# Interaction tower: layer-2 sums for two blocks side by side, a padded last layer, and gathered rows ordered on ScalarE

### What is the reference?

```python
e = jnp.stack([tbl_0[ids[:, 0]], ..., tbl_31[ids[:, 31]]], axis=1)      # (2048, 32, 16)
x0 = xk = e
for W in (W0, W1, W2):                                                  # (32, 32 or 64, 64)
    xk = jax.nn.relu(jnp.einsum('bmd,bhd,mhk->bkd', x0, xk, W))
    outs.append(jnp.sum(xk, axis=2))                                    # (2048, 64) each
z = jnp.concatenate(outs, axis=1)
h = jnp.concatenate([z, dense_ctx], axis=1)                             # 192 + 16 columns
h = jnp.maximum(h @ W_top1 + b_top1, 0.0)                               # 512
h = jnp.maximum(h @ W_top2 + b_top2, 0.0)                               # 256
y = h @ W_top3                                                          # 1
```

### What was edited?

- Layer 2's sums over the dims are made for two blocks in one go: an even block writes rows 0 to 63 of `top_ps`, an odd one rows 64 to 127. The last two blocks stay single. For the odd blocks the weights of the first dense layer get a third plane in which the dense columns stand first.
- The small matmuls follow a new table, `WORK`: the sums and the dense layers of two blocks stand in consecutive units, and ScalarE copies each result out in the unit after.
- The last dense layer's weights are padded with zeros from 1 to 64 columns.
- From step 3 on ScalarE copies the gathered rows into the order `emb_by_dim`, and VectorE transposes from there, one product later in the unit than before.
- `zp` has 3 slots in place of 4, the gather's scratch 4096 bytes in place of 8192, and `top_z` is split in two tiles.

```diff
+def small_work():
+    work = {(2, 2 * c, 1): ("fold01", c) for c in range(BLOCKS)}
+    for q in range(BLOCKS // 2 - 1):
+        t = 4 * q + 4
+        places = [(2, t, 0), (1, t + 2, 0), (1, t + 2, 1), (2, t + 1, 0), (2, t + 1, 1), (1, t + 3, 0), (1, t + 3, 1)]
+        work.update(zip(places, [("fold2", q)] + [(kind, c) for c in (2 * q, 2 * q + 1) for kind in ("h1", "h2", "y")]))
+    work[2, STEPS - 2, 0] = ("fold2", BLOCKS // 2 - 1)
+    work[2, STEPS - 1, 0], work[2, STEPS - 1, 1] = ("h1", BLOCKS - 2), ("h2", BLOCKS - 2)
+    return work
...
-        wt3 = sb("wt3", [P, TOP2 // P, 1])
+        wt3 = sb("wt3", [P, TOP2 // P, HID])
...
+        emb_by_dim = sb("emb_by_dim", [P, DLOW, GATHERS, DHIGH])
...
+        def layer2_blocks(q):
+            if q < BLOCKS // 2 - 1:
+                return [2 * q, 2 * q + 1]
+            return [BLOCKS - 2] if q == BLOCKS // 2 - 1 else [BLOCKS - 1]
+
+        def half_rows(c):
+            return slice(c % 2 * HID, c % 2 * HID + HID)
...
             def transpose(s):
-                dve.wait_ge(gathered[s % EMBS], 16 * GATHERS * (s // EMBS + 1))
+                if s < FIRST_STEPS:
+                    dve.wait_ge(gathered[s % EMBS], 16 * GATHERS * (s // EMBS + 1))
+                    places = emb[s % EMBS][:, :, :].rearrange("p f (h d) -> p d (f h)", h=DHIGH)
+                else:
+                    dve.wait_ge(emb_ordered, s - FIRST_STEPS + 1)
+                    places = emb_by_dim[:, :, :, :].rearrange("p d f h -> p d (f h)")
...
                 nc.vector.transpose(out=x0t[s % X0TS][:, :].rearrange("p (d b) -> p d b", d=DLOW),
-                                    in_=emb[s % EMBS][:, :, :].rearrange("p f (h d) -> p d (f h)", h=DHIGH)
-                                    ).then_inc(x0t_ready, 1)
+                                    in_=places).then_inc(x0t_ready, 1)
...
-                    if (layer, g) == (2, 0) and i == (2 if s == 0 else 1) and s + 3 < STEPS:
+                    if (layer, g) == (2, 0) and i == 2 and s + 3 < STEPS:
                         transpose(s + 3)
...
+            def order(s):
+                act.wait_ge(gathered[s % EMBS], 16 * GATHERS * (s // EMBS + 1))
+                act.wait_ge(x0t_ready, s)
+                nc.scalar.activation(emb_by_dim[:, :, :, :],
+                                     emb[s % EMBS][:, :, :].rearrange("p f (h d) -> p d f h", h=DHIGH), ACT.Copy
+                                     ).then_inc(emb_ordered, 1)
...
                     fill(n + 1)
+                if (layer, g) == (2, 0) and s + FIRST_STEPS < STEPS:
+                    order(s + FIRST_STEPS)
...
+                if n > 0 and UNITS[n - 1] in WORK:
+                    kind, which = WORK[UNITS[n - 1]]
...
-                dims = DLOW if c == BLOCKS - 1 else DLOW // 2
+                dims = DLOW if blocks == [BLOCKS - 1] else DLOW // 2
                 for d in range(dims):
-                    ins = nc.tensor.matmul(top_ps[0:HID, 2, :], fold[:, :], block_columns(2, c, d),
-                                           start=d == 0, stop=d == dims - 1)
+                    for c in blocks:
+                        ins = nc.tensor.matmul(top_ps[half_rows(c), 2, :], fold[:, :], block_columns(2, c, d),
+                                               start=d == 0, stop=d == dims - 1)
...
-                    ins = nc.tensor.matmul(top_ps[0:1, 0, :], wt3[:, u, :], top_h2[:, u, :],
+                    ins = nc.tensor.matmul(top_ps[0:HID, 0, :], wt3[:, u, :], top_h2[:, u, :],
```

More of the change, by code:

```diff
@@ L152 @@
 READERS = {(s, j): tile_readers(s, j) for s in range(STEPS) for j in range(ROT)}
-def top_order():
[L157 to L165, removed]
+def small_work():
[7 more added lines that the diff above has]
+    return work
+WORK = small_work()
+def top_order():
+    last = [("y", BLOCKS - 2), ("fold2", BLOCKS // 2), ("h1", BLOCKS - 1), ("h2", BLOCKS - 1), ("y", BLOCKS - 1)]
+    return [WORK[key] for key in UNITS if key in WORK] + last
 TURN = {key: n for n, key in enumerate(top_order())}
@@ L196, in build @@
         wk = [sb("w1_sb", [P, HALVES * ROT, HID]), sb("w2_sb", [P, HALVES * ROT, HID])]
-        wt1 = sb("wt1", [P, 2, TOP1])
+        wt1 = sb("wt1", [P, 3, TOP1])
         wt2 = sb("wt2", [P, TOP1 // P, TOP2])
-        wt3 = sb("wt3", [P, TOP2 // P, 1])
+        wt3 = sb("wt3", [P, TOP2 // P, HID])
         bt1 = sb("bt1", [P, TOP1 // P])
@@ L214, in build @@
         xs = [sb(f"x{n + 1}_sb", [P, STEPS_PER_BLOCK, BANK]) for n in range(3)]
-        xsum = [sb(f"x{n + 1}_sum", [P, STEPS_PER_BLOCK * ROWS_HI, RUN // 2]) for n in range(3)]
+        xsum = [sb(f"x{n + 1}_sum", [P, 1 if n < 2 else 2, STEPS_PER_BLOCK * ROWS_HI, RUN // 2]) for n in range(3)]
         zv = sb("zv", [P, RING, 2, STEP])
-        zp = sb("zp", [P, POOL_RING, 2, STEP])
-        top_z = [sb("top_z_even", [P, 2, BLOCK]), sb("top_z_odd", [P, 2, BLOCK])]
+        zp = sb("zp", [P, 3, STEP])
+        top_z01 = [sb(f"top_z01_{n}", [P, BLOCK]) for n in range(3)]
+        top_z2d = [sb("top_z2d_even", [REST + DIM, BLOCK]), sb("top_z2d_odd", [P, BLOCK])]
         top_h1 = sb("top_h1", [P, TOP1 // P, BLOCK])
@@ L234, in build @@
         gathered = [sem(f"gathered{n}") for n in range(EMBS)]
+        emb_ordered = sem("emb_ordered")
         x0t_ready, sq_ready = sem("x0t_ready"), sem("sq_ready")
@@ L246, in build @@
         top_written, top_read = sem("top_written"), sem("top_read")
-        y_ready, out_written = sem("y_ready"), sem("out_written")
+        zeroed, out_written = sem("zeroed"), sem("out_written")
         block = ctx.enter_context(nc.Block())
+        def layer2_blocks(q):
[4 more added lines that the diff above has]
+            return slice(c % 2 * HID, c % 2 * HID + HID)
         def loads(c):
@@ L265, in load_dense @@
             def load_dense(c):
-                sp.dma_start(top_z[c % 2][REST:REST + DIM, 1, :], dense_t[:, c * BLOCK:(c + 1) * BLOCK]
+                first = 0 if c % 2 else REST
+                sp.dma_start(top_z2d[c % 2][first:first + DIM, :], dense_t[:, c * BLOCK:(c + 1) * BLOCK]
                              ).then_inc(dense_in[c % 2], 16)
@@ L304, in _ @@
                              (wt2[:, :, :], w_top2.rearrange("(t p) n -> p t n", p=P)),
-                             (wt3[:, 0, :], w_top3[0:P, :]), (wt3[:, 1, :], w_top3[P:2 * P, :]),
+                             (wt3[:, 0, 0:1], w_top3[0:P, :]), (wt3[:, 1, 0:1], w_top3[P:2 * P, :]),
                              (bt1[:, :], b_top1), (bt2[:, :], b_top2)):
@@ L308, in _ @@
             load_dense(0)
+            sp.wait_ge(zeroed, 1)
+            sp.dma_start(wt1[0:DIM, 2, :], w_top1[Z_COLS:Z_COLS + DIM, :]).then_inc(w_in, 16)
+            sp.dma_start(wt1[HID:P, 2, :], w_top1[P:Z_COLS, :]).then_inc(w_in, 16)
+            load_dense(1)
             write_scratch(0, [0])
@@ L325, in _ @@
                         load_rot(t + 3, j)
-                if t % 2 == 1 and t + 1 < STEPS:
-                    c = (t + 1) // 2
-                    if c >= 2:
+                if t % 4 == 2 and t > 2:
+                    for c in (t // 2 - 1, t // 2):
                         sp.wait_ge(top_written, TURN["h1", c - 2] + 1)
-                    load_dense(c)
+                        load_dense(c)
             sp.wait_ge(out_written, 16 * BLOCKS)
@@ L338, in gather @@
                     if s >= EMBS:
-                        pool.wait_ge(x0t_ready, s - EMBS + 1)
+                        pool.wait_ge(x0t_ready, min(s - EMBS, FIRST_STEPS - 1) + 1)
+                    if s >= EMBS + FIRST_STEPS:
+                        pool.wait_ge(emb_ordered, s - EMBS - FIRST_STEPS + 1)
                 nc.gpsimd.indirect_dma_start(emb[s % EMBS][:, i, :], None, tables,
@@ L353, in product @@
                     pool.wait_ge(zp_used, n + 1 - POOL_RING)
-                nc.gpsimd.tensor_tensor(out=zp[:, n % POOL_RING, 0:tiles, :],
+                nc.gpsimd.tensor_tensor(out=zp[:, 2 * g:2 * g + tiles, :],
                                         in0=rot[s % SETS][:, first:first + tiles, :],
@@ L361, in add_halves @@
                 pool.wait_ge(evacuated, GROUP[layer, 2 * c + 1] + 1)
-                if c > 0:
-                    pool.wait_ge(top_written, TURN["fold2" if layer == 2 else "fold01", c - 1] + 1)
+                if layer < 2 and c > 0:
+                    pool.wait_ge(top_written, TURN["fold01", c - 1] + 1)
+                if layer == 2 and c > 1:
+                    pool.wait_ge(top_written, TURN["fold2", c // 2 - 1] + 1)
                 pattern = [[STEPS_PER_BLOCK * BANK, P], [RUN, STEPS_PER_BLOCK * ROWS_HI], [1, RUN // 2]]
-                nc.gpsimd.tensor_tensor(out=xsum[layer][:, :, :], in0=bass.AP(xs[layer], 0, pattern),
+                nc.gpsimd.tensor_tensor(out=xsum[layer][:, c % 2 if layer == 2 else 0, :, :], in0=bass.AP(xs[layer], 0, pattern),
                                         in1=bass.AP(xs[layer], RUN // 2, pattern), op=ALU.add
@@ L425, in transpose @@
```

(76 more changed lines are left out.)

### What did one profiled run look like?

The page is one execution under the profiler, slowest core; times in us unless marked ns, Lnnn a source line. Parts: engine busy times, 40 slices in busy tenths (PEclk is TensorE's granted clock), DMA queues, the critical chain, the costliest instruction groups (busy, mean ns, idle before and its releaser), DMA issues.

```text
span 1171.1 us, 17388 instructions
## 1 busy us (share of the span) xinstructions
PE 1127.2 (96%) x6884; PEld 557.0 (48%) x6884; DVE 1104.5 (94%) x567; ACT 268.1 (23%) x464; POOL 945.5 (81%) x691
## 2 busy tenths in 40 slices
PE   1789999999999999999999999999999999999998
PEld 0233344363544636455464645546364453635445
DVE  0799999999999999999999999999999999999993
ACT  0012222222222222222222222222213222222211
POOL 7788888888888888888888888888888888884440
PEclk9999999999999999999999999999999999999999
DMA  3687656667665667756566775656776565676230
GB/s 104 236 268 254 200 182 204 205 224 247 218 209 152 208 210 242 247 191 193 171 214 222 247 242 170 200 174 213 240 247 213 144 207 203 227 246 210 70 73 1
DMA packets 106929, 231.99 MB, mean 198 GB/s; under 512 B 20096, under 2 KB 37776, under 8 KB 106848
## 3 DMA queue, kind: packets, MB, share of 16 engines
q1 hardware_dynamic: 53952, 160.70, 38.2%
q10 hardware_dynamic: 36512, 65.95, 20.0%
q0 software_dynamic: 16384, 4.23, 3.4%
HBM read 156.87 MB, written 8.40 MB: 141 GB/s over the span
## 4 chain that ended last, share of the span: by engine, by line
PE 87%; DVE 5%; POOL 4%; issue 2%; DMA 1%; ACT 0%; ACTq 0%; SPq 0%; DVEq 0%; POOLq 0%
PE acc L590 78%; DVE zv L414 5%; POOL emb L340 2%; PE top_ps L705 2%; PE acc L639 1%; PE top_ps L692 1%; PE top_ps L695 1%; POOL zp L354 1%; PE top_ps L679 1%; PE top_ps L666 1%; PE top_ps L713 1%; DMA rot<-x_rows 0%; ACT x_sb L498 0%; DMA emb<-tables,idx 0%; DMA x_rows<-x0t 0%
## 5 line engine op out<-in xcount | busy, mean ns | idle before, releaser
L414 DVE TENSOR_TENSOR zv<-x_ps,rot 128x2048 f32<-128x2048 f32 (+1 forms) x532 | 1087.9, 2115 | 23.3 <-PE acc L590 8.5
L590 PE MATMUL acc<-zv,w_sb 128*64 128x512 f32 x3412 | 788.3, 593 | 8.0 <-DVE zv L414 7.3
L340 POOL DMA_INDIRECT emb<-tables,idx x512 | 487.6, 952 | 140.7 <-issue 132.9
L590 PEld LDWEIGHTS acc<-zv,w_sb 128*64 128x64 f32 x3412 | 316.9, 137 | 376.3 <-issue 252.9
L354 POOL TENSOR_TENSOR zp<-rot,x_rep 128x1024 f32<-128x1024 f32 x125 | 398.6, 3189 | 39.7 <-DMA x_rep<-x_sb 25.5
L463 ACT ACTIVATE x_ps<-x_rep 128x1024 f32<-128x1024 f32 x125 | 129.0, 1032 | 339.6 <-DMA x_rep<-x_sb 175.0
L590 PE MATMUL acc<-zp,w_sb 128*64 128x512 f32 x684 | 174.8, 593 | 0.5 <-POOL zp L354 0.4
L498 ACT ACTIVATE x_sb<-acc 128x256 f32<-128x256 f32 (+1 forms) x128 | 59.4, 490 | 341.4 <-PE acc L590 341.0
L590 PE MATMUL acc<-zv,w 128*64 128x256 f32 x1024 | 119.9, 387 | 2.9 <-DVE zv L414 2.9
L590 PEld LDWEIGHTS acc<-zp,w_sb 128*64 128x64 f32 x684 | 63.4, 137 | 84.5 <-issue 63.1
L590 PEld LDWEIGHTS acc<-zv,w 128*64 128x64 f32 x1024 | 71.2, 138 | 49.8 <-DVE zv L414 10.8
(11 more groups left out here) (35 smaller groups left out, 206.2 us busy)
## 6 DMA issues: line engine op xcount, KB each, us to landing
rot<-x_rows SPq DMA_DIRECT2D x256, 512.0 KB, 8.8
x_rep<-x_sb ACTq DMA_DIRECT2D x250, 256.0 KB
quad<-x_rows SPq DMA_DIRECT2D x30, 512.0 KB, 4.0
emb<-tables,idx POOLq DMA_INDIRECT x512
x_rows<-x0t SPq DMA_DIRECT2D x122, 64.0 KB
w_sb<-w SPq DMA_DIRECT2D x2, 512.0 KB, 4.8
wt<-w_top SPq DMA_DIRECT2D x1, 512.0 KB, 6.4
x_rows<-x0t ACTq DMA_DIRECT2D x6, 64.0 KB
```

The lines of the kernel that those rows point to most:

```text
L340: nc.gpsimd.indirect_dma_start(emb[s % EMBS][:, i, :], None, tables, bass.IndirectOffsetOnAxis(ap=idx[:, s, i:i + 1], axis=0)).then_inc(ga ...
L414: nc.vector.tensor_tensor(out=zv[:, n % RING, 0:tiles, :], in0=bass.AP(x_ps[slot(unit)], 0, [[STEP, P], [0, tiles], [1, STEP]]), in1=rot[s ...
L590: ins = nc.tensor.matmul(acc[bank][HID * ab:HID * ab + HID, 0:width], weights, z[:, ab * BANK + n * width:ab * BANK + (n + 1) * width], st ...
```

### How fast was the old version?

| | |
|---|---|
| time, median of 3 (lowest to highest) | 1173.69 us (1173.04 to 1175.54) |
| the profiled execution: its own time / its span | 1172.86 / 1171.1 us |
| TensorE (PE) busy | 1127.2 us (96%) |
| VectorE (DVE) busy | 1104.5 us (94%) |
| GpSimd (POOL) busy | 945.5 us (81%) |
| ScalarE (ACT) busy | 268.1 us (23%) |
| busy between 400 and 800 us: PE / DVE / POOL | 400.00 / 396.10 / 347.26 of 400 us |
| idle of ScalarE's fill (L463) until a replicated load landed | 175.0 us, 54 times, longest 7.9 us |
| idle of VectorE's products (L414) until TensorE freed a buffer | 8.5 us, 17 times, longest 0.6 us |

### Faster or slower?

New time over old: 1.0025, so close to no change.

| | before | after |
|---|---|---|
| time, median (lowest to highest, 15 runs each) | 1173.21 us (1173.04 to 1175.54) | 1176.32 us (1176.08 to 1178.92) |
| ratio, 95% interval | | 1.0025 (1.0018 to 1.0033) |
| span of the profiled execution | 1171.1 us | 1175.7 us |

The kernel became 0.25% slower, 3.1 us by the medians. The profiled execution after is one of the longer ones: of the 15 spans, ten lie between 1174.3 and 1174.6 us.

A forecast was written before the change was run, and what follows sets the result against it. TensorE was taken to set the pace, with VectorE just ahead and GpSimd just keeping up. From 1173.7 us, 7.5 came off (6.2 sums, 1.3 last layer) and 1 was added: 1167.2 us, 8 times in 10 between 1163.3 and 1171.2.

The forecast's parts named there:

- TensorE setting the pace: Between 400 and 800 us TensorE was busy 400.0 of 400 us, so time taken from it comes off the path.
- stay just ahead: VectorE, busy 396.1 of 400 us, must follow the faster TensorE; with cheaper transposes and 3.9 us idle it would.
- the sum: Whole kernel: 1173.7 us less 7.5 on TensorE, plus 1 for places where GpSimd or a copy is late: 1167.2 us.
- Layer 2's sums: On TensorE, pairing fourteen of sixteen blocks saves 0.056 us for each of 112 records, 6.2 us.
- The padded last layer: On TensorE, 64 columns bring the last top layer from 0.150 to 0.130 us per record, 1.3 us less.
- the estimated 0.3: On VectorE, a transpose of 256 ordered columns might take 0.3 us, against 0.637 before.
- 8 to 10: On VectorE, cheaper transposes from ordered columns save some 8 to 10 us over 29 steps.
- just keep up: GpSimd needs 68.58 us per block, 0.68 below the pace; TensorE gives up about 0.5, so GpSimd manages.
- The strongest way to the other side: Top layers behind ScalarE's in-order queue: 0.5 us held up per step costs 16 us, giving 1183 us; slower had chance 0.08.

### Why was the prediction wrong?

The prediction was 1167.2 us, 6 us less than before; measured were 1176.32 us, 3.1 us more.

**The main cause: the new places of the small matmuls, not their amount.** The change puts the sums and the dense layers of two blocks into eight of nine consecutive units and leaves one small sum for the following two steps. With the dense layers spread again over the kinds of units that they had before, and all else of the change kept, the kernel took 1168.50 us: 7.8 us less than the change and 0.44% less than before.

**How it loses.** VectorE and TensorE are coupled by four product buffers, about 2.1 us of VectorE each. In the crowded two steps TensorE has more to do than VectorE; they took 70.75 us, and VectorE stopped for 2.36 us. In the next two VectorE is the slower; they took 67.86 us, and TensorE waited about 1.45 us for products. Four steps took 138.61 us, before 138.51; with the layers spread 137.14. Two more runs show which engine limits where. With layer 2's sums issued one after the other, which is more work for TensorE, the crowded two steps grew by 0.50 us and the next two not at all; without the ordering on ScalarE, which is 0.2 us more for VectorE per transpose, the crowded two grew by 0.03 us and the next two by 0.39.

**The step that failed.** The prediction began with TensorE setting the pace, so that each microsecond taken from it shows in the time, and had VectorE, with 3.9 us idle per 400, stay just ahead. Both held for the old order, in which the load of the steps was nearly even, and not for the new one, where VectorE sets the pace in every second pair of steps and what TensorE saved went into its own waiting. I read the load as an average over 400 us (400.0 busy) and never added it up for the units that the new table names.

The Trainium skill, Perfetto Trace Analysis, Optimization Strategy, says that where the most contended engine changes over time, interleaving the regimes may help. The runs here agree: spreading is that interleaving, and gave 7.8 us against the crowded order.

**The terms of the sum.** The sum took 7.5 us off TensorE and added 1. TensorE's own pace, read where it has no wait worth naming, fell from 138.51 us per four steps before to 137.14 us with the layers spread; that is 1.37 us, or about 11 us over the 32 steps (an estimate), more than the sum. The parts were off as well. Layer 2's sums were expected to give 6.2 us; their busy time fell by 7.3 (15.6 to 8.3), and with the sums of the two blocks issued one after the other the kernel took 1180.25 us, 3.9 us more than the change (that is against two sums in one unit, not against the old places). The padded last layer was expected to give 1.3 us; its busy time stayed at 9.6 to 9.7 us, yet with one column of weights put back (in the kernel with the layers spread) the time rose from 1168.50 to 1172.05 us, so it is worth 3.5 us. That these two make 7.4, next to the 7.5, is luck: they were measured in different orders of the small matmuls. Busy time misled both ways, because it does not count how a small group keeps its neighbours from overlapping. The transposes fell from 0.637 to 0.430 us, not to the estimated 0.3, about 6 us over 29 steps in place of 8 to 10. Without the ordering on ScalarE, and with the transpose at its old place, the kernel took 1179.15 us, 2.8 us more than the change; the sum had put this gain at nothing.

**GpSimd.** That it can just keep up with a TensorE faster by 0.5 us per block was right: with the dense layers spread, where TensorE gained 0.7 us per block, both took 137.14 us per four steps, twice the 68.58 read before within 0.02. TensorE's rows show no wait for it there, so it did not hold this kernel; that it would stop a further gain is likely and not tested.

**The kernel with the layers spread comes near the forecast by luck too.** It took 1168.50 us, against 1167.2 forecast. By the profiles the stretch from the transpose of step 3 to that of step 31 became about 9 us shorter than before (964.99 to 957.91 us, with the transpose one product, about 2.1 us, later in its unit); the end behind it became about 3.5 us longer (111.68 to 113.08 us, and the same 2.1), and the start came 1.4 us later (94.43 to 95.81). The sum had neither the larger gain nor the longer end.

**The strongest way to the other side was named wrongly.** I had ScalarE's in-order queue holding up the copies between the dense layers. The small matmuls waited for ScalarE 1.3, 0.5, 1.2 and 0.7 us, once each and in the last block only, and the same before the change. The dense layers one unit apart did cost the gain, but through TensorE's load.

**Where the 3.1 us lie.** The crowding explains why nothing was gained, not why the kernel became slower: the steady part changed by 0.1 us per four steps. From the transpose of step 31 to the end the change took 111.43 us, before 111.68; but the transpose now stands one product (about 2.1 us) later, so the end is about 1.9 us longer. The kernel without the ordering, which has the transpose at the old place, took 113.67 us there, 2.0 more than before. In that stretch the trace has the dense layers of two blocks (first dense layer at 1081.17 and 1110.61) where before had one (1087.85): a pair waits for its second block, so the first block's layers come two steps later, and at the end no lighter steps follow. No run isolates this part. The rest, about 1 us, would be in the start, which varies between runs: at the transpose of step 3 seven profiles lie between 94.43 (before) and 96.93 us (after), the five experiments at 94.85 to 95.81. Moving the new loads out of the start gave 1176.85 us, so they are not the cause; whether the change makes the start later by some tenths of a microsecond stays open.

### What carries over to other kernels?

When two engines are both near full, ask where in the order a piece of work stands, not only how large it is: add up each engine's load over stretches no longer than the buffers between them bridge. Work that is gathered into a burst costs twice, once when the other engine runs out of buffers and once when it cannot catch up. And before counting a saving, read the pace of the third engine: here GpSimd at 68.58 us per block was 0.68 us below the pace, and spreading the dense layers brought the two level.

### What did the hardware show that was not expected?

TensorE's busy time said 398.26 of 400 us while 8 records took 2.11 us in place of 1.72; only the distance of starts showed the wait. The Trainium skill, Perfetto Trace Analysis, Identifying the Most-Contended Engine, says that TensorE's matmul busy time is not a good measure of how close a kernel is to the roofline. This trace agrees in that 99.6% busy hid the wait.

Weights of 1 column among weights of 64 cost far more than their busy time: padded with zeros to 64, the last layer's busy time stayed at 9.6 to 9.7 us and the time fell by 3.5 us (1172.05 to 1168.50 us), 0.2 us for each of 16 blocks. The Trainium skill, TensorEngine Tiling (Array Packing), Key Properties, says that changing the tiling mode drains TensorE. The trace fits this, in that the neighbours overlap with the padded layer and not with the narrow one; that the step from 64 columns to 1 is such a change is not shown here.

VectorE's transpose of 256 columns took 0.637 us from rows that it picks 32 bytes apart and 0.430 us from the copy in which its columns stand side by side. The copy itself cost ScalarE 0.668 us, more than the transpose it shortens, but on an engine with time to spare.

At the start TensorE ran its first contraction slowly, for a time that differed from run to run. The timeline of the kernel after, and that of the kernel with the sums one after the other:

```profile
33.24 1.98 PE L643 MATMUL acc<-zv,w 128*64 128x256 f32 x8 [2.80 <-DVE zv L448]
35.90 5.39 PE L643 MATMUL acc<-zv,w 128*64 128x256 f32 x24 [0.69 <-DVE zv L448]
```

```profile
33.91 3.35 PE L643 MATMUL acc<-zv,w 128*64 128x256 f32 x16 [2.81 <-DVE zv L448]
37.56 1.08 PE L643 MATMUL acc<-zv,w 128*64 128x256 f32 x8 [0.30 <-DVE zv L448]
38.81 1.08 PE L643 MATMUL acc<-zv,w 128*64 128x256 f32 x8 [0.17 <-DVE zv L448]
```

The 24 records after 35.90 took 1.8 us for every 8, all 32 of them slow; in the other run the first 16 were as slow (3.35 us), and then 8 took 1.08 us at 37.56. The granted clock stands at 1.00, the level of 2.4 GHz, in both stretches, so that view does not show the difference. TensorE had been idle for 2.8 us before the first of these records in both runs, so the idle time does not tell them apart. The 32 records took 8.05 us in the one profile (33.24 to 41.29) and 5.98 in the other (33.91 to 39.89), 0.69 and 0.47 us of it waits for products: about 2 us of the start.
